# Local attention: norms and rotations a step behind, values projected once

## The diff under test

- v is projected once per tile. ScalarE evicts it three times: all 128 tokens to `v`, tokens 0 to 63 to the lower partitions of the tile's `vo`, tokens 64 to 127 to the upper partitions of the next tile's `vo`. The first window's scores, its mask and its weights have their two halves of 64 keys swapped to match. The ring of values has 6 places instead of 4.
- GpSimd takes inverse norms and adds rotations of the tile one step back; transposes of q and k come two steps back, scores and softmax three, transposed weights and the weighted sum four, output projections and the eviction of their input five. `prod` has two buffers.
- VectorE multiplies by the tables first, then takes the maxima, then sums the squares; the products wait for the squares.
- ScalarE does the first four exponentials of a step before the evictions of v, and the other four behind them.

```diff
@@ -2045,7 +2045,7 @@
     INNER = H * D
     PAD = WINDOW
     N = NT
-    BANKS, VRING, QRING = 5, 4, 3
+    BANKS, VRING, QRING = 5, 6, 3
     with ExitStack() as ctx:
         ph = Phase(nc, ctx, f"l1l{layer}")
         w = ph.sb("w", [P, 3 * INNER])
@@ -2059,10 +2059,10 @@
         sq = ph.sb("sq", [P, 2, INNER])
         ss, rn = ph.sb("ss", [P, 4, 2 * H]), ph.sb("rn", [P, 4, 2 * H])
         turnable = ph.sb("turnable", [P, 2, 2, INNER])
-        prod = ph.sb("prod", [P, 2, 2, INNER])
+        prod = ph.sb("prod", [P, 2, 2, 2, INNER])
         qT = ph.sb("qT", [P, QRING, PAIRS, P])
         kT = ph.sb("kT", [P, 2, PAIRS, PAD + SEQ])
-        v = ph.sb("v", [P, VRING, 2, INNER])
+        v, vo = ph.sb("v", [P, VRING, INNER]), ph.sb("vo", [P, VRING, INNER])
         nm, bias, s, r = (ph.sb(n, [P, 2, 2, PAIRS]) for n in ("nm", "bias", "s", "r"))
         p = ph.sb("p", [P, 2, 2, PAIRS, P])
         pT = ph.sb("pT", [P, 2, 2, PAIRS, P])
@@ -2096,6 +2096,7 @@
             def _(dve):
                 dve.memset(half[:], -0.5)
                 dve.memset(kT[:], 0.0)
+                dve.memset(vo[:, 0], 0.0)
                 dve.wait_ge(loaded, 16 * 6)
                 for qt in range(TPS):
                     dve.tensor_tensor(tables[:, qt], tables[:, qt], scales[:].unsqueeze(2).to_broadcast([P, 2, 2, D]), ALU.mult)
@@ -2106,11 +2107,11 @@
         clear(nc, ph.sems)
 
         order = []
-        for at in range(N + 5):
-            order += [(kind, at - late) for kind, late in (("q", 0), ("k", 0), ("v", 0), ("vo", 0), ("pe0", 3), ("pe1", 3), ("qT", 1), ("kT", 1))
+        for at in range(N + 6):
+            order += [(kind, at - late) for kind, late in (("q", 0), ("k", 0), ("v", 0), ("pe0", 4), ("pe1", 4), ("qT", 2), ("kT", 2))
                       if 0 <= at - late < N]
-            if at >= 4 and (at - 4) % TPS == TPS - 1:
-                order.append(("y", (at - 4) // TPS))
+            if at >= 5 and (at - 5) % TPS == TPS - 1:
+                order.append(("y", (at - 5) // TPS))
         where = {task: (i % BANKS, i // BANKS) for i, task in enumerate(order)}
         live = lambda n: 0 <= n < N
 
@@ -2138,8 +2139,8 @@
                 if kind == "q" and qt == 0:
                     pe.wait_ge(h_ready, b + 1)
                 ps = fill_wait(pe, task)
-                first = qt * P + (0 if kind == "vo" else PAD)
-                part = {"q": 0, "k": 1, "v": 2, "vo": 2}[kind]
+                first = qt * P + PAD
+                part = {"q": 0, "k": 1, "v": 2}[kind]
                 mm = pe.matmul(ps, h[:, b % 2, first:first + P], w[:, part * INNER:(part + 1) * INNER], start=True, stop=True)
                 mm.then_inc(full(task), 1)
 
@@ -2156,8 +2157,9 @@
                         for e in range(2):
                             rows = slice(64 * e, 64 * e + 64)
                             first = qt * P + 64 * u
-                            mm = pe.matmul(ps_s[64 * u:64 * u + 64, e, i, :], qT[rows, n % QRING, i, 64 * u:64 * u + 64],
-                                           kT[rows, b % 2, i, first:first + P], start=False, stop=True, skip_group_check=True,
+                            keys = kT[rows, b % 2, i, first:first + P].rearrange("p (s k) -> p s k", s=2)
+                            mm = pe.matmul(ps_s[64 * u:64 * u + 64, e, i, :].rearrange("p (s k) -> p s k", s=2), qT[rows, n % QRING, i, 64 * u:64 * u + 64],
+                                           keys if u else keys[:, ::-1, :], start=False, stop=True, skip_group_check=True,
                                            tile_position=(64 * e, 64 * u))
                 mm.then_inc(s_ready, 1)
 
@@ -2181,13 +2183,13 @@
 
             def weigh(n):
                 pe.wait_ge(pT_ready, 2 * (n + 1))
-                pe.wait_ge(v_ready, 2 * (n + 1))
+                pe.wait_ge(v_ready, n + 1)
                 at_least(pe, o_taken, n)
                 for i in range(PAIRS):
                     for u in range(2):
                         for e in range(2):
                             head = 2 * i + e
-                            mm = pe.matmul(ps_o[64 * e:64 * e + 64, i, 64 * u:64 * u + 64], v[:, n % VRING, 1 - u, head * D:(head + 1) * D],
+                            mm = pe.matmul(ps_o[64 * e:64 * e + 64, i, 64 * u:64 * u + 64], (v if u else vo)[:, n % VRING, head * D:(head + 1) * D],
                                            pT[:, n % 2, e, i, 64 * u:64 * u + 64], start=True, stop=True, tile_position=(0, 64 * e))
                 mm.then_inc(pv_done, 1)
 
@@ -2199,25 +2201,24 @@
                     mm = pe.matmul(ps, wo[:, i, :], oT[:, b % 2, i, :], start=(i == 0), stop=(i == PAIRS - 1))
                 mm.then_inc(full(task), 1)
 
-            for at in range(N + 5):
+            for at in range(N + 6):
                 if live(at):
                     project("q", at)
                     project("k", at)
-                if live(at - 2):
-                    scores(at - 2)
+                if live(at - 3):
+                    scores(at - 3)
                 if live(at):
                     project("v", at)
-                    project("vo", at)
-                if live(at - 3):
-                    turn_p(at - 3, 0)
-                    turn_p(at - 3, 1)
-                if live(at - 1):
-                    turn("qT", at - 1)
-                    turn("kT", at - 1)
-                if at >= 4 and (at - 4) % TPS == TPS - 1:
-                    output((at - 4) // TPS)
-                if live(at - 3):
-                    weigh(at - 3)
+                if live(at - 4):
+                    turn_p(at - 4, 0)
+                    turn_p(at - 4, 1)
+                if live(at - 2):
+                    turn("qT", at - 2)
+                    turn("kT", at - 2)
+                if at >= 5 and (at - 5) % TPS == TPS - 1:
+                    output((at - 5) // TPS)
+                if live(at - 4):
+                    weigh(at - 4)
 
         @block.scalar
         def _(act):
@@ -2227,11 +2228,13 @@
                 at_least(act, summed, 2 * (n - 1) + which + 1)
                 act.activation(sq[:, which, :], ps, ACT.Square).then_inc(squared, 1)
 
-            def take_v(kind, n):
-                task = (kind, n)
+            def take_v(n):
+                task = ("v", n)
                 ps = take_wait(act, task)
-                at_least(act, pv_done, n - VRING + 1)
-                act.copy(v[:, n % VRING, 0 if kind == "v" else 1, :], ps).then_inc(v_ready, 1)
+                at_least(act, pv_done, n - VRING + 2)
+                act.copy(v[:, n % VRING, :], ps)
+                act.copy(vo[0:64, n % VRING, :], ps[0:64, :]).then_inc(v_ready, 1)
+                act.copy(vo[64:P, (n + 1) % VRING, :], ps[64:P, :])
                 act.drain().then_inc(free(task), 1)
 
             def exps(n, e):
@@ -2266,23 +2269,21 @@
                     act.wait_ge(filled[bank], nth + 1)
                 act.copy(oT[:, b % 2, :, qt * P:(qt + 1) * P], ps_o[:]).then_inc(o_taken, 1)
 
-            for at in range(N + 5):
+            for at in range(N + 6):
                 if live(at):
                     square("q", at)
                     square("k", at)
-                if live(at - 4):
-                    take_o(at - 4)
+                if live(at - 5):
+                    take_o(at - 5)
+                if live(at - 3):
+                    exps(at - 3, 0)
                 if live(at):
-                    take_v("v", at)
+                    take_v(at)
+                if live(at - 3):
+                    exps(at - 3, 1)
                 if live(at - 2):
-                    exps(at - 2, 0)
-                if live(at):
-                    take_v("vo", at)
-                if live(at - 2):
-                    exps(at - 2, 1)
-                if live(at - 1):
-                    take_turned("qT", at - 1)
-                    take_turned("kT", at - 1)
+                    take_turned("qT", at - 2)
+                    take_turned("kT", at - 2)
 
         @block.vector
         def _(dve):
@@ -2299,9 +2300,10 @@
             def products(kind, n):
                 which, qt = (0 if kind == "q" else 1), n % TPS
                 task = (kind, n)
-                at_least(dve, prod_taken, 2 * (n - 1) + which + 1)
+                at_least(dve, prod_taken, 2 * (n - 2) + which + 1)
+                dve.wait_ge(squared, 2 * n + which + 1)
                 ps = take_wait(dve, task).rearrange("p (h d) -> p h d", d=D)
-                dve.tensor_tensor(prod[:, which].rearrange("p a (h d) -> p a h d", d=D), ps.unsqueeze(1).to_broadcast([P, 2, H, D]),
+                dve.tensor_tensor(prod[:, n % 2, which].rearrange("p a (h d) -> p a h d", d=D), ps.unsqueeze(1).to_broadcast([P, 2, H, D]),
                                   tables[:, qt, which].unsqueeze(2).to_broadcast([P, 2, H, D]), ALU.mult).then_inc(prod_ready, 1)
                 dve.drain().then_inc(free(task), 1)
 
@@ -2331,29 +2333,29 @@
```

(43 more changed lines are left out.)

## The program it belongs to

```python
for l in range(2):                          # two layers
    h = shift_token(x)                      # second half of the features from the token before
    q, k, v = split(h @ wqkv, 3)            # 128 -> 3 x 512, 8 heads of 64
    q = l2norm(q) * q_scale;  k = l2norm(k) * k_scale
    q, k = rotary_xpos(q, k)                # t * cos * scale + rotate_half(t) * sin * scale, 1/scale for k
    # windows of 64 queries; keys and values: the window before and the own one
    sim = (8 * q) @ k.T, masked outside i - 64 <= j <= i and before the first key
    o = softmax(sim) @ v
    x = x + o @ wo
    x = x + geglu(layernorm(shift_token(x)))
```

## Baseline

| | before |
|---|---|
| time, median of 3 runs | 3734.8 us (3731.42 to 3751.38) |
| profiled execution, its own time | 3729.7 us |
| profiled execution, span | 3727.9 us |
| TensorE busy in the span | 2864.9 us (77%) |
| VectorE busy | 2064.9 us (55%) |
| ScalarE busy | 1811.3 us (49%) |
| GpSimd busy | 1140.0 us (31%) |
| projections of q, k, v, vo (L2143) | 260.8 us in 512 matmuls |
| exponentials (L2245) | 228.0 us in 512 |
| evictions of v and vo (L2234) | 75.2 us in 128 |

### Its profile

How to read it: one execution, slowest core, us unless ns; L and a number is a source line. 1 busy time by engine, 2 the same in 40 slices (tenths; PEclk the granted TensorE clock), 3 DMA queues, 4 the chain that set the end, 5 groups by cost and what they waited for, 6 DMA issues and landing times. The chain is left out here.

```text
span 3727.9 us, 48528 instructions
## 1 busy us (share of the span) xinstructions
PE 2864.9 (77%) x15668; PEld 1356.7 (36%) x15668; DVE 2064.9 (55%) x3806; ACT 1811.3 (49%) x3830; POOL 1140.0 (31%) x1089
## 2 busy tenths in 40 slices
PE   6888866548888688867888766649997698886787
PEld 3588711212222344432444422434443122222433
DVE  3664367346773566633666523545555488863577
ACT  5617455415555566652666643322223067776222
POOL 0150323033432588810888600150000423300000
PEclk8988968757888899978999988869999589998799
DMA  1051000022220000000000000000000222200000
GB/s 37 23 85 13 3 0 0 5 55 53 53 54 2 20 1 1 2 7 19 1 1 1 1 7 5 1 27 1 0 0 10 51 53 53 48 7 1 22 0 23
DMA packets 87307, 69.65 MB, mean 19 GB/s; under 512 B 42936, under 2 KB 80592, under 8 KB 86832
## 3 DMA queue, kind: packets, MB, share of 16 engines
q1 hardware_dynamic: 87088, 66.93, 8.6%
HBM read 47.51 MB, written 19.40 MB: 18 GB/s over the span
## 5 line engine op out<-in xcount | busy, mean ns | idle before, releaser
L1277 DVE TENSOR_REDUCE l3a_mx<-l3a_psa 128x1 f32<-128x512 f32 x512 | 320.6, 685 | 107.0 <-PE l3a_psa L1126 103.4
L1216 ACT ACTIVATE l3a_pt<-l3a_pss 128x512 f32<-128x512 f32 x512 | 270.8, 602 | 93.3 <-PE l3a_pss L1136 89.9
L1274 DVE CUSTOM_DVE_ANT_0 l1a_psa<-l1a_psa,l1a_maskw 128x384 f32<-128x384 f32 (+3 forms) x512 | 239.1, 521 | 133.1 <-PE l1a_psa L1126 130.7
L2143 PE MATMUL l1l_psm<-l1l_w,l1l_h 128*128 128x512 f32 x512 | 260.8, 634 | 35.9 <-POOLq L2360 33.7
L1216 ACT ACTIVATE l1a_pt<-l1a_pss 128x256 f32<-128x256 f32 (+3 forms) x512 | 190.1, 449 | 156.8 <-PE l1a_pss L1136 154.2
L2245 ACT ACTIVATE l1l_p<-l1l_pss,l1l_bias,l1l_rn 128x128 f32<-128x128 f32 x512 | 228.0, 454 | 34.4 <-DVE l1l_bias L2314 16.9
L1711 ACT ACTIVATE l2fx_sg<-l2fx_psa 128x512 f32<-128x512 f32 (+1 forms) x136 | 81.3, 598 | 241.4 <-PE l2fx_psa L1656 241.4
L2367 POOL TENSOR_TENSOR l1l_rn<-l1l_ss,l1l_half 128x16 f32<-128x16 f32 x64 | 187.2, 2925 | 10.0 <-issue 9.4
L2379 POOL TENSOR_TENSOR l1l_turnable<-l1l_prod 128x256 f32<-128x256 f32 x256 | 180.4, 726 | 30.8 <-issue 30.5
L2294 DVE TENSOR_REDUCE l1l_ss<-l1l_sq 128x8 f32<-128x512 f32 x128 | 87.5, 686 | 156.4 <-ACT l1l_sq L2228 156.0
L1126 PE MATMUL l3a_psa<-l3a_kst,l3a_qst 48*128 48x512 bf16 x512 | 145.6, 425 | 26.2 <-DMA l3a_kst<-l3a_scratch 19.4
(11 more groups left out here) (531 smaller groups left out, 6443.7 us busy)
## 6 DMA issues: line engine op xcount, KB each, us to landing
l1a_scratch<-l1a_parts SPq DMA_DIRECT2D x8, 768.0 KB, 3.5
l1a_qst<-l1a_scratch SPq DMA_DIRECT2D x96, 64.0 KB
l1a_kst<-l1a_scratch SPq DMA_DIRECT2D x96, 64.0 KB
l3a_scratch<-l3a_parts SPq DMA_DIRECT2D x8, 768.0 KB, 3.4
l3a_qst<-l3a_scratch SPq DMA_DIRECT2D x96, 64.0 KB
l3a_kst<-l3a_scratch SPq DMA_DIRECT2D x96, 64.0 KB
l0t_w<-in_L_attn_toeplitz SPq DMA_DIRECT2D x32, 80.0 KB, 2.1
l_a_scratch<-l0d_tt SPq DMA_DIRECT2D x1, 2048.0 KB, 6.3
```

Of the source, the lines that this page charges most:

```text
L1216: act.activation(pt[:, n % NPT, g, q_from(kt):SEQ], ps_s[:, (n * G + g) % RING, q_from(kt):SEQ], ACT.Exp, scale=SCALE).then_inc(exped, 1)
L1274: dve.tensor_tensor_reduce(ps_a[:, (n * G + g) % RING, 0:wd], ps_a[:, (n * G + g) % RING, 0:wd], maskw[:, SEQ - wd:], 1.0, -3e38, ALU.add, ...
L1277: dve.tensor_reduce(of, ps_a[:, (n * G + g) % RING, 0:wd], AX.X, ALU.max).then_inc(a_taken, 1)
L2143: mm = pe.matmul(ps, h[:, b % 2, first:first + P], w[:, part * INNER:(part + 1) * INNER], start=True, stop=True)
```

## A guess before measuring

The prediction took ScalarE's chain, waiting for VectorE's bias, to bound all 64 local-attention steps at 12.65 us against a mean of 11.23: 91 us, plus about 4 us filling per layer, about 97 us slower, 3830 us (3780 to 3868).

## Timing with the edit

Change in run time: +3.6%.

The changed kernel took 3867.6 us (median of 4 runs, 3850.9 to 3876.1) against 3733.1 us before: a ratio of 1.0361, 95% interval 1.0325 to 1.0397, 134 us slower. The profiled executions differ by 146 us (3875.7 us, its span 3873.9 us, against 3729.7 us). The two layers of local attention account for 133 of them; 12 us lie in the stages ahead of the first layer, which the change leaves alone.

What follows compares the result with a forecast made beforehand.

Steps and rivals of the forecast that it cites:

- the ordinary step: Local-attention step without output projection, 10.54 us before: ScalarE's chain from square to square was to make it 12.65 us.
- the output step: Local-attention step with an output projection, 13.32 us before: claimed to take 12.65 us too, its 3 us fitting TensorE's freed time.
- its terms, 91 and 8: Whole local attention: 64 steps x (12.65 - 11.23) = 91 us, plus a filling step of about 4 us per layer.
- ScalarE's loop: ScalarE's step from the square of q to the kT copy's end: 10.25 us before, claimed to become 12.65 us.
- Its two terms: Added to ScalarE's step: bias 1.1 us later behind VectorE's products, and 1.15 us for two v copies behind the first exponentials.
- TensorE's new slack: Time freed on TensorE by removing one projection; claimed to hold the 3 us of an output step.
- One more filling step in each layer: Each of the two local-attention layers: one extra step to fill the sequence, about 4 us each.
- The way to the other side: Local attention: exponentials not waiting for the bias, GpSimd's 10.2 us binding; 64 x 1.0 us saved, near 3670 us; faster 0.08.

## Review

### Why the prediction was right on the direction and on the ordinary step, and missed the output step

The prediction said 3830 us in a range of 3780 to 3868 us, slower with a chance of 0.87; the time was 3867.6 us, 0.4 us inside the range. The loss forecast was 97 us (its terms, 91 and 8, add up to 99), the measured one 134 us. That the time still fell into the range is luck in part: two misses of opposite sign stand in the sum, as this table of the profiled executions shows.

| part of the loss, both layers | forecast | measured |
|---|---|---|
| ordinary steps | 48 x 2.11 = 101 us | 40 steps, 78 us |
| output steps | 16 x -0.67 = -11 us | 12 steps, 45 us |
| filling and emptying | 8 us | -12 us in the first five steps, 22 us behind the last square |
| sum | 99 us | 133 us |

The prediction counted all 64 steps as running at full length. From the first five steps of a layer to its last square there are only 26, so 52 in both.

- **That ScalarE's loop takes over, right.** It was said that nothing can start the squares of the next tile sooner, because the exponentials wait for a bias that stands behind both products, and the kT copy stands behind the exponentials. In the trace ScalarE waited 3.60 us for the bias in ordinary steps, and when the copies of v were moved ahead of the exponentials that wait shrank to 0.30 us in the step looked at and the kernel took 3750.2 us instead of 3867.6.
- **The ordinary step, 12.65 us forecast, 12.48 measured.** Its two terms held: the first exponential came 5.17 us after the square and not 4.16, 1.0 us for the forecast 1.1; from there to the second four exponentials it took 3.78 us and not 2.72, 1.06 us for the forecast 1.15. A copy of half the partitions cost as much as one of all, which had been left open: 0.58 us against 0.59 us.
- **The output step, the step that failed.** It was said that output steps, too, would take 12.65 us, because their 3 us fit in TensorE's new slack. They took 16.6 to 17.9 us, most about 17.2. The slack was there, but it could not be used: with one projection less in the ring of five banks the output projection takes over the bank of v and no longer that of the second v, and v's bank is now freed behind the copies that were put behind the exponentials. The projection waited 4.4 us for ScalarE, then ran in 5.98 us instead of 3.60, since the granted clock had fallen, and the rest of TensorE's step stood behind it. With the output projection put one place ahead, so that it takes over another bank, output steps fell to 12.5 to 12.9 us and the kernel took 3803.5 us: 64 us of the 134 are this. The forecast counted TensorE's work and left out which bank the output projection inherits, though that can be read from the list `order`.
- **One more filling step in each layer, 8 us forecast for both.** From the last square of a layer to the next stage it is 11 us longer in each (53.4 to 64.8 us, 54.2 to 65.3 us), and the first five steps are together 6 us shorter in the first layer (48.0 to 41.7 us) and 5 us in the second. The net of 10 to 11 us is near the forecast, but it is the difference of two larger terms that were not forecast.
- **The way to the other side**, that the exponentials need not wait and GpSimd's 10.2 us bound the step: GpSimd waited 209 us for the inverse of the softmax sums over the whole run, and no run came near 3670 us. When the copies were moved, the loop through VectorE's copies of the transposed weights and TensorE took over: the shortest steps were 10.7 us, most 11 to 12.3 us.

The main cause, then: the copies of v, put between the exponentials, lengthen ScalarE's loop and hold the bank that the output projection inherits. Moving these three copies ahead of the exponentials alone took 117 of the 134 us back. Of the rest, 17 us, the trace of that kernel shows where it lies: its two layers are 18 us longer than in the kernel before, 15 us in the 52 steps past the first five and 18 us behind the last squares, with 15 us less in the first five. Why is not settled by a run. The granted clock in the stage was 0.90 against 1.00 before, and squares waited for projections of 3.47 us instead of 1.98. Projecting v twice in it, to give TensorE its old work back, brought the clock only to 0.92 and the time up to 3776.8 us.

### What to carry to other kernels

Where engines run fixed programs in step, write down for each engine the chain from one step's start to the next, with its waits for other engines, and take the longest; a busy share does not show it. ScalarE was busy for only 47% of the span of the changed kernel, and its chain, with the waits for VectorE in it, still set the step. When a task is taken out of a ring of banks, look up for every remaining task whose bank it now inherits and when that one is freed, above all for the rare task, here one in 29. And an order that shortens one chain may lengthen another. With VectorE's sums put back ahead of the products the changed kernel gained 32 us, but on top of the moved copies of v the same edit cost 48 us, because the products then freed the banks of the transposes late.

### What the runs showed of the hardware that was not expected

TensorE's granted clock was 1.00 in this stage before (1350 to 1550 us) and 0.83 to 0.92 in the changed kernel and in all its variants, also in those with as many projections as before. At the lower clock, 1.2 GHz, the projections of q and k take up to 3.78 us instead of 1.98. In the changed kernel this followed waits of about 4 us for VectorE or ScalarE: behind a wait of 3.72 us they took 3.53 us. Such long waits were not needed for it. With VectorE's sums put first TensorE was not idle for more than about 1.8 us at a time in this stretch, and its clock was 0.83, the lowest of all; in the kernel before its longest idle time there was under 1 us.

The lower clock cost nothing in the steps where ScalarE's loop had the last word: they stayed at 12.46 us with projections of 3.78 us. Where TensorE had it, it did cost: with v projected twice in the changed kernel, output steps took 14.87 us with their eight matmuls at 3.67 us and 16.58 us with 5.37 us.

A tiny VectorE operation can be held by GpSimd. The bias (128x8) takes 0.17 us at its shortest, but in the kernel with VectorE's sums put ahead of the products it took 1.02 us in this step (timeline):

```profile
1491.30 1.04 POOL L2386 TENSOR_TENSOR l1l_turnable<-l1l_turnable,l1l_rn 128x512 f32<-128x512 f32 x1 [0.16 <-issue]
1491.35 1.02 DVE L2316 TENSOR_TENSOR l1l_bias<-l1l_nm,l1l_rn 128x8 f32<-128x8 f32 x1
```

It starts 0.05 us behind a GpSimd operation of 1.04 us and ends 0.03 us after it; in the changed kernel its median is 0.25 us and its longest 0.72 us. No run takes the GpSimd operation away, so the hold is read from the times alone. The Trainium skill, page "SBUF — State Buffer", section "SBUF: two separate sides", says that VectorE and GpSimd share a port pair under an exclusive lock, held for the whole instruction, and that a VectorE operation with two SBUF inputs needs it against a GpSimd operation that reads SBUF. The bias has two such inputs, and by that rule the row agrees.
